# Local q and k in a fused attention kernel: inverse norm first, rotation second, and the squares and sums moved between engines

## The edit

ScalarE squares the projection straight from PSUM into `sq`. VectorE sums, multiplies the projection in PSUM by the inverse norm into `raw_qk`, and multiplies that by the cosine table. GpSimd multiplies `raw_qk` by the sine table and adds the two rotary terms. TensorE waits for that sum. The inverse norm of k on ScalarE moves from the end of its step to just behind the copy of the second half of turned q. VectorE makes the scaled k and its cosine term at the end of step n and no longer at the start of step n+1.

```diff
 GpSimd
-                    sine(0, q_copied, q_rot, q_sin)
-                    wait(gp, k_ss, n)
-                    gp.tensor_tensor(sq, raw_qk[:, 0], raw_qk[:, 0], ALU.mult).then_inc(q_sq, 1)
+                    sine(0, q_norm, q_rot, q_sin)
+                    rotated(0, q_cos, q_sin, q_rot)
...
-                    gp.wait_ge(k_copied, n + 1)
-                    gp.wait_ge(q_ss, n + 1)
-                    gp.tensor_tensor(sq, raw_qk[:, 1], raw_qk[:, 1], ALU.mult).then_inc(k_sq, 1)
-                    sine(1, k_copied, k_rot, k_sin)
+                    sine(1, k_norm, k_rot, k_sin)
+                    rotated(1, k_cos, k_sin, k_rot)
 ScalarE
-                    act.activation(raw_qk[:, s].rearrange("p h d -> p (h d)"),
-                                   bank[:, 2 * s:2 * s + 2, :].rearrange("p b n -> p (b n)"), ACT.Copy).then_inc(done, 1)
+                    act.activation(sq.rearrange("p h d -> p (h d)"),
+                                   bank[:, 2 * s:2 * s + 2, :].rearrange("p b n -> p (b n)"), ACT.Square).then_inc(done, 1)
...
                     turned(0, 0, qT[:, 0:4, :], qT_ready, 2 * n + 2, qT_read)
+                if on(n, 0):
+                    inverse_norm(1, k_ss, k_norm, k_floor, k_ln, k_rn)
...
-                if on(n, 0):
-                    inverse_norm(1, k_ss, k_norm, k_floor, k_ln, k_rn)
 TensorE
-                    pe.wait_ge(k_norm, n)
+                    pe.wait_ge(k_rot, n)
...
-                    pe.wait_ge(q_norm, n + 1)
+                    pe.wait_ge(q_rot, n + 1)
 VectorE
+                def normalised(k, s, scaled, sined, done):
+
                     ve.wait_ge(scaled, k + 1)
-                    ve.tensor_tensor(qkr[:, s], qkr[:, s], rn[:, s].unsqueeze(2).to_broadcast([P, H, DH]), ALU.mult).then_inc(done, 1)
+                    wait(ve, sined, k)
+                    ve.tensor_tensor(raw_qk[:, s], bank[:, 2 * s:2 * s + 2, :].rearrange("p b (h d) -> p (b h) d", d=DH),
+                                     rn[:, s].unsqueeze(2).to_broadcast([P, H, DH]), ALU.mult).then_inc(done, 1)
+
+                def cosine(k, tk, lk, s, normed, turned, done):
+
+                    ve.wait_ge(normed, k + 1)
+                    wait(ve, turned, 2 * k)
+                    ve.tensor_tensor(qkr[:, s], raw_qk[:, s], tab(lk, tk, s, 0).to_broadcast([P, H, DH]), ALU.mult).then_inc(done, 1)
...
-                if on(n, 1):
-                    normalised(n - 1, 1, k_rot, k_rn, k_norm)
...
-                    cosine(0, q_copied, qT_ready, q_cos)
-                    sum_squares(0, q_sq, q_rn, q_ss)
-                    rotated(0, q_cos, q_sin, q_rot)
+                    sum_squares(n, 0, q_sq, q_rn, q_ss)
...
-                    normalised(n, 0, q_rot, q_rn, q_norm)
+                    normalised(n, 0, q_rn, q_sin, q_norm)
+                    cosine(n, t, l, 0, q_norm, qT_ready, q_cos)
...
-                    cosine(1, k_copied, kT_ready, k_cos)
-                    sum_squares(1, k_sq, k_rn, k_ss)
+                    sum_squares(n, 1, k_sq, k_rn, k_ss)
...
-                    rotated(1, k_cos, k_sin, k_rot)
+                    normalised(n, 1, k_rn, k_sin, k_norm)
+                    cosine(n, t, l, 1, k_norm, kT_ready, k_cos)
```

More of the change, by code:

```diff
@@ L349, in build @@
         kT_ready = sem("kT_ready")
-        k_copied = sem("k_copied")
         k_cos = sem("k_cos")
@@ L387, in build @@
         qT_ready = sem("qT_ready")
-        q_copied = sem("q_copied")
         q_cos = sem("q_cos")
@@ L701, in it, with sine, rotated @@
             def it(n, t, l):
-                def sine(s, copied, rotated, done):
-                    gp.wait_ge(copied, n + 1)
-                    wait(gp, rotated, n)
+                def sine(s, normed, added, done):
+                    gp.wait_ge(normed, n + 1)
+                    wait(gp, added, n)
                     gp.tensor_tensor(rots[:, s], raw_qk[:, s], tab(l, t, s, 1).to_broadcast([P, H, DH]), ALU.mult).then_inc(done, 1)
+                def rotated(s, cosined, sined, done):
+                    gp.wait_ge(cosined, n + 1)
+                    gp.wait_ge(sined, n + 1)
+                    halves = lambda v: v.rearrange("p h (u f) -> p h u f", u=2)
+                    gp.tensor_tensor(halves(qkr[:, s]), halves(qkr[:, s]), halves(rots[:, s])[:, :, ::-1, :], ALU.add).then_inc(done, 1)
                 if on(n, 0):
-                    sine(0, q_copied, q_rot, q_sin)
-                    wait(gp, k_ss, n)
-                    gp.tensor_tensor(sq, raw_qk[:, 0], raw_qk[:, 0], ALU.mult).then_inc(q_sq, 1)
+                    sine(0, q_norm, q_rot, q_sin)
+                    rotated(0, q_cos, q_sin, q_rot)
                 if on(n, 0) and t % PHASES:
@@ L782, in it, with squared @@
             def it(n, t, l):
-                def copied(s, projected, sined, squared, done):
+                def squared(s, projected, summed, value, done):
                     act.wait_ge(projected, n + 1)
-                    wait(act, sined, n)
-                    wait(act, squared, n)
-                    act.activation(raw_qk[:, s].rearrange("p h d -> p (h d)"),
-                                   bank[:, 2 * s:2 * s + 2, :].rearrange("p b n -> p (b n)"), ACT.Copy).then_inc(done, 1)
+                    wait(act, summed, value)
+                    act.activation(sq.rearrange("p h d -> p (h d)"),
+                                   bank[:, 2 * s:2 * s + 2, :].rearrange("p b n -> p (b n)"), ACT.Square).then_inc(done, 1)
                 def values(k, m):
@@ L816, in it @@
                 if on(n, 0):
-                    copied(0, q_proj, q_sin, q_sq, q_copied)
+                    squared(0, q_proj, k_ss, n, q_sq)
                 if on(n, 3):
@@ L846, in it @@
                     inverse_norm(0, q_ss, q_norm, q_floor, q_ln, q_rn)
-                    copied(1, k_proj, k_sin, k_sq, k_copied)
+                    squared(1, k_proj, q_ss, n + 1, k_sq)
                 if on(n, 1):
@@ L1377, in it, with sum_squares @@
             def it(n, t, l):
[L1379 to L1389, removed]
-                    ve.tensor_reduce(ss[:, s], sq, AX.X, ALU.add).then_inc(done, 1)
[L1392 to L1401, removed]
-                    ve.wait_ge(scaled, k + 1)
-                    ve.tensor_tensor(qkr[:, s], qkr[:, s], rn[:, s].unsqueeze(2).to_broadcast([P, H, DH]), ALU.mult).then_inc(done, 1)
+                def sum_squares(k, s, squared, scaled, done):
+                    ve.wait_ge(squared, k + 1)
+                    wait(ve, scaled, k)
+                    ve.tensor_reduce(ss[:, s], sq, AX.X, ALU.add).then_inc(done, 1)
+                def normalised(k, s, scaled, sined, done):
+                    ve.wait_ge(scaled, k + 1)
+                    wait(ve, sined, k)
[5 more added lines that the diff above has]
+                    ve.tensor_tensor(qkr[:, s], raw_qk[:, s], tab(lk, tk, s, 0).to_broadcast([P, H, DH]), ALU.mult).then_inc(done, 1)
                 if on(n, 2):
```

## The program it belongs to

```python
q, k, v = split(x @ Wqkv)                 # 16 heads of 64
q = q / max(norm(q), 1e-12) * q_scale     # k in the same way
q = q * cos * scale + rotate_half(q) * sin * scale
k = k * cos / scale + rotate_half(k) * sin / scale
```

## Where the time went without the edit

| | |
|---|---|
| time of the kernel, median of 3 | 2522.63 us |
| span of the profiled execution | 2518.3 us |
| TensorE busy in it | 2265.4 us (90%) |
| VectorE busy | 2057.7 us (82%) |
| ScalarE busy | 1707.1 us (68%) |
| GpSimd busy | 948.0 us (38%) |
| the stretch 1900 to 1918.7 us: TensorE, VectorE, ScalarE, GpSimd busy | 18.08, 16.29, 14.14, 9.05 us |

### Profiler output for the unedited kernel

One profiled execution on the slowest core, in us unless ns is written; L12 is line 12 of the kernel. 1 busy time (PEld: TensorE's weight loads), 2 busy tenths in 40 slices (PEclk: granted clock), 3 DMA queues, 4 the chain that ended last, 5 costly groups with the idle time before them and its releaser, 6 DMA issues. The chain is left out here.

```text
span 2518.3 us, 93383 instructions
## 1 busy us (share of the span) xinstructions
PE 2265.4 (90%) x36660; PEld 1450.2 (58%) x36660; DVE 2057.7 (82%) x2724; ACT 1707.1 (68%) x3578; POOL 948.0 (38%) x562
## 2 busy tenths in 40 slices
PE   3689999995799999999999999999999999999994
PEld 2233333332467667676666766766666676667663
DVE  7587878766788888888788888888878888888884
ACT  1246666673577777777677776777777777677773
POOL 2401010000555544454445444444444454444440
PEclk8799999997999999999999999999999999999996
DMA  4401211010111121111211112111121111211110
GB/s 119 55 2 19 23 23 19 2 43 1 27 32 32 29 56 49 28 33 31 58 42 31 31 28 63 41 31 31 38 56 37 32 32 38 61 32 32 29 32 22
DMA packets 69820, 89.42 MB, mean 36 GB/s; under 512 B 23118, under 2 KB 38556, under 8 KB 69356
## 3 DMA queue, kind: packets, MB, share of 16 engines
q1 hardware_dynamic: 63238, 73.44, 11.7%
q0 software_dynamic: 5056, 8.65, 2.7%
q10 hardware_dynamic: 1080, 1.18, 0.3%
HBM read 28.48 MB, written 4.39 MB: 13 GB/s over the span
## 5 line engine op out<-in xcount | busy, mean ns | idle before, releaser
L707 POOL TENSOR_TENSOR arena<-arena 128x1024 f32<-128x1024 f32 x192 | 465.3, 2424 | 300.9 <-ACT arena L789 300.9
L761 ACT ACTIVATE arena<-bank 128x512 f32<-128x512 f32 (+3 forms) x640 | 317.6, 551 | 221.8 <-PE bank L958 129.4
L1042 PEld LDWEIGHTS bank<-ident,arena 128*128 128x128 f32 x3072 | 340.6, 142 | 183.9 <-issue 117.9
L814 ACT ACTIVATE arena<-bank 128x512 f32<-128x512 f32 x768 | 418.2, 605 | 25.7 <-PE bank L1042 22.5
L1042 PE MATMUL bank<-ident,arena 128*128 128x128 f32 x3072 | 420.2, 280 | 13.9 <-DVE arena L1403 8.2
L724 POOL TENSOR_TENSOR arena<-arena 128x1024 f32<-128x1024 f32 x96 | 182.3, 1899 | 631.2 <-ACT arena L789 631.2
L1269 DVE TENSOR_REDUCE arena<-bank 128x1 f32<-128x1024 f32 (+7 forms) x384 | 335.4, 908 | 96.5 <-PE bank L939 53.1
L1036 PE MATMUL bank<-wqk,arena 128*128 128x512 f32 x768 | 388.9, 630 | 19.5 <-issue 16.2
L789 ACT ACTIVATE arena<-bank 128x1024 f32<-128x1024 f32 x192 | 196.4, 1023 | 305.9 <-PE bank L1036 301.7
L1390 DVE TENSOR_REDUCE arena<-arena 128x16 f32<-128x1024 f32 x192 | 233.6, 1216 | 139.0 <-POOL arena L713 133.0
L1383 DVE TENSOR_TENSOR arena<-bank,arena 128x1024 f32<-128x1024 f32 x192 | 234.2, 1220 | 8.0 <-ACT arena L789 5.1
(11 more groups left out here) (157 smaller groups left out, 3496.3 us busy)
## 6 DMA issues: line engine op xcount, KB each, us to landing
arena<-arena SPq DMA_DIRECT2D x768, 64.0 KB, 2.0
arena<-qk_parts POOLq DMA_DIRECT2D x54, 128.0 KB, 9.4
wqk<-in_L_ffn_Wqkv SPq DMA_DIRECT2D x12, 512.0 KB, 3.8
qk_parts<-arena SPq DMA_DIRECT2D x24, 128.0 KB, 2.4
wv<-in_L_ffn_Wqkv SPq DMA_DIRECT2D x6, 512.0 KB, 4.1
wo<-in_L_ffn_Wo SPq DMA_DIRECT2D x6, 512.0 KB, 4.0
w<-in_L_ffn_W SPq DMA_DIRECT2D x6, 341.0 KB, 3.3
out<-x SPq DMA_DIRECT2D x1, 1024.0 KB, 5.1
```

The costliest lines, as they stand in the source:

```text
L707: gp.tensor_tensor(rots[:, s], raw_qk[:, s], tab(l, t, s, 1).to_broadcast([P, H, DH]), ALU.mult).then_inc(done, 1)
L761: act.activation(ring[:, u % 8, lo:QC], bank[:, 4 + u % 3, lo:QC], ACT.Exp, scale=SCALE1).then_inc(exp_done, 1)
L814: act.activation(dst, bank[:, src + b, :].rearrange("p (k t) -> p k t", k=4), ACT.Copy).then_inc(done, 1)
L1042: last = pe.transpose(bank[:, out + b, P * (i % 4):P * (i % 4) + P], src[:, i].rearrange("p h d -> p (h d)"), ident[:, :])
```

## Measured

The kernel now needs 36.5% more time.

The changed kernel took 3442.23 us (median of 4 runs, 3434.25 to 3446.79) against 2520.95 us (median of 4, the three above and one more), a ratio of 1.365 with a 95% interval of 1.362 to 1.368. The range of the prediction ended at 3070 us. The span of the profiled execution went from 2518.3 to 3432.4 us, so a step of the pipeline grew by 914.1 / 96 = 9.5 us. Forecast were 4.9. The mean step can be read from the first and the last of GpSimd's 192 sine products, which lie some 95.5 steps apart: 1817.9 us before and 2726.0 us after, that is 19.0 and 28.5 us a step.

What follows compares the result with a forecast made beforehand. TensorE was taken to bound the pipeline; new waits of 2.9 us (q) and 2.0 us (k) make a step 23.6 us, and 96 steps of 4.9 us about 470 us: 2990 us, 8 times in 10 between 2890 and 3070.

Steps and rivals of the forecast that it cites:

- TensorE bounds the pipeline: In each step TensorE is busy 18.08 of 18.7 us; by busy time alone nothing should get slower, but dependences change order.
- the losses on q and on k: TensorE's waits before the turns lose about 2.9 us for q and another 2.0 for k; neither hides the other.
- the sine product takes 2.40 us in the new order: GpSimd's sine product, now in series behind the scaled copy, was put at 2.40 us, with TensorE waiting twice a step.
- The add behind it: GpSimd's two-operand add of the rotary terms, in series after the sine product, was taken at 2.3 us.
- the clock costs nothing: A lower granted clock in TensorE's new gaps would add time, but busy share stays near 76%; no time was added.

## Review

### Why the direction was right and the size wrong

**The main cause.** The changed kernel is slower because scaling, sine product, add and turn stand in series behind the inverse norm, for q and for k, and TensorE, which works in order, waits for each: 651.0 us in all, where it waited for nothing on GpSimd before. Before, only one VectorE pass of 1.23 us stood there, as the sine product ran while the norm was being made. With the sine product alone taken out of that series (it then multiplied values of the tile before, while the norm was being made), at equal work on every engine, the kernel took 2885.83 us instead of 3442.23. Those 556 us, of a loss of 921, hold the product's place in the series and also what comes with it: its being held up by VectorE, and a part of the clock's fall (0.93 in that run, 0.861 in the changed kernel, 0.965 in the kernel before). The other 365 us were not divided; scaling, cosine product and add still stood in series in that run, and TensorE still waited for the add, 2.32 us in the step shown.

**How the loss divides.** The series brought two side effects: GpSimd's sine product was held up by VectorE's cosine product, and TensorE's clock fell. With the cosine product reading PSUM and added products in TensorE's gaps, both were off and the kernel took 3013.76 us beside 2525.95 us for the kernel before: 488 us are the bare series. Putting the held-up sine product back, with the gaps filled, gave 3230.66 us: 217 us. Leaving the gaps empty gave 3442.23 us: 212 us. (The three make 917 and not 921, as the kernel before took 5 us more beside these runs.) The division is good to some tens of us: with the gaps filled, k's turn came late in more than a quarter of the steps, by 48 us in all without the held-up product and by 61 us with it, so the bare series may be somewhat less and the clock's part somewhat more. The last two depend on each other somewhat: taking away the held-up product alone, with the gaps empty, gave 273 us, and the clock rose with it from 0.861 to 0.888.

**That TensorE bounds the pipeline and nothing should get slower by busy time, but that the order of dependences costs time: right.** The changed kernel has its busiest engine at 75% and is 36% slower; TensorE's transposes waited 651.0 us for GpSimd's add.

**That the losses on q and on k add up, to a step of 23.6 us: right for the bare series.** With both side effects off a step measured 23.8 us. Its four stretches were each within 0.3 us of what the forecast adds up: from the turn of k to the scaling of q 6.5 us (forecast 6.7), on to the turn of q 6.3 (6.1), to the scaling of k 4.5 (4.7), to the turn of k 6.4 (6.1). The kernel took 488 us more than the kernel before, where 470 were forecast.

**That the sine product takes 2.40 us in the new order: wrong, this step failed.** It took 3.38 us in the mean. The duration was read from a place where VectorE's neighbouring passes had one input in PSUM. The same trace of the kernel before had others: its longest sine product took 3.07 us, begun at 735.94 us while a VectorE pass with both inputs in SBUF ran until 736.76. In the new order VectorE's cosine product starts at the same instant, and both its inputs are in SBUF. With only its source moved to PSUM, GpSimd's product fell to 2.37 us. That is 1.0 us twice a step, some 190 us over 96 steps; between the two kernels with filled gaps, one with and one without the held-up product, 217 us were measured. The add behind it was taken at 2.3 us and measured 2.35. The Trainium skill says of this, in the page "SBUF — State Buffer", section "Who interferes with whom": "A DVE instruction with two SBUF inputs contends with a GpSimd instruction that reads SBUF". By that rule the product would be held up in the changed kernel and not with the cosine product from PSUM; the traces agree, with 3.38 and 2.37 us.

**That the clock costs nothing, as the share of busy time stays near 76%: wrong, this step failed.** The forecast named a lower granted clock in the new gaps and put it at nothing. TensorE was busy 75%, as said, and its granted clock over the six layers was 0.85 nonetheless, where it had been 0.99. TensorE now stood still ahead of a turn for 3.4 us in the mean. In the step at 2602.58 us it was 4.4, 2.9 and 4.4 us, and after these gaps its products took nearly twice as long: the 16 transposes of the k turn 3.68 us instead of 1.97. In single half steps the clock was 0.74 to 0.95, a mixture of its two levels of 1.2 and 2.4 GHz. And the slow products stand in the same loop, ahead of the next inverse norm, so they lengthen it: the stretch from the turn of k to the scaling of q took 9.3 us instead of 6.5. With two and four added products in the gaps and nothing else changed, the clock of the run was 0.963 (0.861 without them) and the kernel 212 us faster. The Trainium skill's page "TensorE: Matmul & The Clock Gate", section "What's actually happening", has the clock of the array set between 1.2 and 2.4 GHz by how busy it has been of late; that fits the run with the filling, whose clock rose from 0.861 to 0.963 with nothing but added products.

**The range, 2890 to 3070.** It allowed some 80 us for what slows the kernel beyond the sum. Each of the two missing terms alone is more than twice that.

### What to carry to other kernels

Before an operation is moved, write down what will stand between the last late value (here the inverse norm) and the engine that bounds the kernel, and sum those durations; total work per engine says nothing of it. Take a duration on GpSimd from a place where VectorE does what it will do in the new order: same start, and inputs in the same memory. Where a change opens waits on TensorE of some microseconds in every turn of a loop, price the loop once at the full clock and once with its products at the slow one, and don't let the mean busy share settle which of the two it is; filler products show the clock's part, but they must be shorter than the gap, or they become the bound themselves.

### What the runs showed of the hardware

When VectorE's cosine product, with both inputs in SBUF, and GpSimd's sine product overlap in the changed kernel, one of them stands still. Mostly VectorE won: it took 1.23 us and GpSimd 3.44, which is 1.06 us over its 2.38. In ten of the 192 pairs VectorE came 0.36 us later, and then it lost. Two rows of the timeline of the changed kernel show one of the ten, and the view behind them has the durations of all cosine products (in ns: least, median, most):

```profile
1863.89 2.38 POOL L705 TENSOR_TENSOR arena<-arena 128x1024 f32<-128x1024 f32 x1 [7.53 <-DVE arena L1390]
1864.25 3.11 DVE L1397 TENSOR_TENSOR arena<-arena 128x1024 f32<-128x1024 f32 x1 [0.63 <-DVE arena L1390]
```

```profile
L1397 DVE TENSOR_TENSOR arena<-arena x192: 1224/1226/3120, 635.4 to 3361.5; 128x1024 f32<-128x1024 f32 x192
```

GpSimd's product is done at 1866.27, and VectorE, begun at 1864.25, ends at 1867.36, about 1.1 us after it, so it seems to have stood still for most of GpSimd's time. GpSimd's add, which runs beside VectorE passes with an input in PSUM or with one input alone, took 2.35 or 2.36 us in the mean in every run here.
